# One ScalarE/TensorE/VectorE kernel for a diagonal LSTM: first chain eleven steps ahead instead of one

### What does this kernel compute?

```python
v = (x - mean) / sqrt(var + 1e-5)            # group norm over 4 channels x 64 x 64, per image
xs = skew(v)                                  # row i shifted right by i: W = 64 columns become 127
i_s = einsum('oi,bihw->bohw', w_is, xs) + b_is
def step(carry, ist):                         # 127 steps, one diagonal each
    h, c = carry
    h_shift = pad(h, one row down)
    gates = ist + w_ss0 @ h_shift + w_ss1 @ h + b_ss
    o, f, i = sigmoid(gates[:3C]); g = tanh(gates[3C:])
    c = f * c + i * g
    h = o * tanh(c)
    return (h, c), h
out = x + unskew(scan(step, i_s))
```

### What does the change do?

Chain 0 makes its steps 0 to 10 ahead of (1, 0), and stays 11 steps ahead: (1, 0), (0, 11), (1, 1), (0, 12) to (1, 115), (0, 126), then (1, 116) to (1, 126) alone. The work on the second half's statistics is dealt out over units 0 to 10. ScalarE takes five images (four of the second half) with one pass of squares about a sampled shift, and TensorE sums their columns by float32 matmuls with the identity. The first block of outputs is stored, and block 3 loaded, ahead of image 14. Input products wait for each gate's sum on its own, and where two units of one chain follow each other, VectorE adds the last h to x before it writes the new one. CATCH_UP is STEPS, so `twice` holds for no unit. The diff, cut to its core:

```diff
-LEAD = 1
+LEAD = 11
+CATCH_UP = STEPS
 HALVES = 2
-SCALAR_STATS = (4, 9, 12)
+SAMPLE = 64
+SCALAR_STATS = (4, 9, 11, 12, 14)
 SLOT = 170
+EARLY = {14: 0}
...
 def plan_units():
 
-    units = [(0, t) for t in range(LEAD)]
-    for t in range(STEPS - LEAD):
-        units += [(1, t), (0, t + LEAD)]
-    return units + [(1, t) for t in range(STEPS - LEAD, STEPS)]
+
+    units, t = [(0, t) for t in range(LEAD)], 0
+    for ahead in range(LEAD, STEPS):
+        for _ in range(2 if ahead >= CATCH_UP and ahead - t > 1 else 1):
+            units.append((1, t))
+            t += 1
+        units.append((0, ahead))
+    return units + [(1, t) for t in range(t, STEPS)]
...
+def twice(u):
+
+    return u > LEAD and UNITS[u][0] == UNITS[u - 1][0] and u + 1 < len(UNITS) and UNITS[u + 1][0] != UNITS[u][0]
...
-            for m in range(B, NB):
-                load_image(m)
+            for m in range(B, NB + 1):
+                if m in EARLY:
+                    store(0, EARLY[m])
+                    load(0, EARLY[m] + XBUF)
+                if m < NB:
+                    load_image(m)
             for k in range(XBUF):
                 load(1, k)
             for c, t in UNITS:
                 k, i = place(t)
-                if i + 1 == BLOCKS[k][1]:
+                if i + 1 == BLOCKS[k][1] and not (c == 0 and k in EARLY.values()):
...
+            def late_chunks(count):
+
+                for n in range(early + taken[0], early + taken[0] + count):
+                    chunk_stats(n)
+                taken[0] += count
+
+            taken = [0]
             for n in range(CHUNKS):
                 chunk_stats(n)
             weight_scales()
@@ -518,21 +552,26 @@
                 k, i = place(t)
                 share = share_at(k, i)
                 cell_update(u, c, t)
+                if u > 0 and UNITS[u - 1][0] == c:
+                    add_x(c, t - 1)
                 if share:
                     normalise_first(c, k + 1, *share)
+                elif u < LEAD:
+                    late_chunks(1)
+                if u > 0 and UNITS[u - 1][0] == c:
+                    dve.wait_ge(s_out[c], added[c])
                 h_high(u, c, t)
                 if u > 0:
                     before, (kb, ib) = UNITS[u - 1][0], place(UNITS[u - 1][1])
                     if share_at(kb, ib):
                         split_low(before, kb + 1, *share_at(kb, ib))
-                if u > 0:
+                if u > 0 and UNITS[u - 1][0] != c:
                     add_x(*UNITS[u - 1])
                 h_low(u, c, t)
                 if share:
                     normalise_rest(c, k + 1, *share)
-                if u + 1 == LEAD:
-                    for n in range(early, early + late):
-                        chunk_stats(n)
+                if u < LEAD:
+                    late_chunks(late * (u + 1) // LEAD - taken[0])
...
+                    if g == F:
+                        last.then_inc(s_read_f, 1)
+                    if g == I:
+                        last.then_inc(s_read_i, 1)
...
+            def squares_piece(number, part):
+
+                m = SCALAR_STATS[number]
+                j, size = m % STAGES, H * W // HALVES
+                for piece in range(part * PIECES // HALVES, (part + 1) * PIECES // HALVES):
+                    act.wait_ge(s_stage[j][piece], 16 * (m // STAGES + 1))
+                shift_of = minus_shift[:, number:number + 1]
+                if part == 0:
+                    act.wait_ge(s_sums, sums_ready(nc.scalar.activation(
+                        junk(part, SAMPLE), image_ap(m, 0, SAMPLE), ACT.Identity, scale=-1.0 / SAMPLE,
+                        accum_out=shift_of)))
+                junk_used.append(sums_ready(nc.scalar.activation(
+                    junk(part, size), image_ap(m, part * size, size), ACT.Square, bias=shift_of,
+                    accum_out=squares[:, number, part:part + 1])))
+
+            def moments_piece(number):
+
+                m = SCALAR_STATS[number]
+                mean_of, second = moments[:, m, 0:1], power2[:, number, 0:1]
+                act.wait_ge(s_columns, number + 1)
+                mean_at = sums_ready(nc.scalar.activation(
+                    junk(0, SUB), banks[1][number % 3][:, 0:SUB], ACT.Identity, scale=1.0 / (H * W), accum_out=mean_of))
+                act.wait_ge(s_sums, junk_used[-1])
+                junk_used.append(mean_at)
+                nc.scalar.activation(squares[:, number, :], squares[:, number, :], ACT.Identity, scale=1.0 / (H * W),
+                                     accum_out=second).then_inc(s_stage_read[m % STAGES], CHUNKS)
+                act.wait_ge(s_sums, mean_at)
+                square_at = sums_ready(nc.scalar.activation(
+                    power2[:, number, 1:2], mean_of, ACT.Square, bias=minus_shift[:, number:number + 1]))
+                act.wait_ge(s_sums, square_at)
+                nc.scalar.activation(moments[:, m, 1:2], power2[:, number, 1:2], ACT.Identity, scale=-1.0,
+                                     bias=second).then_inc(s_act_moments, 1)
 
             def stats_piece(n):
-
-                m, pass_, part = SCALAR_STATS[n // (2 * HALVES)], n // HALVES % 2, n % HALVES
-                j, size = m % STAGES, H * W // HALVES
-                here, junk = image_ap(m, part * size, size), x_lo[:, 1, part, 0:size]
-                if pass_ == 0:
-                    for piece in range(part * PIECES // HALVES, (part + 1) * PIECES // HALVES):
-                        act.wait_ge(s_stage[j][piece], 16 * (m // STAGES + 1))
-                if n >= HALVES:
-                    act.wait_ge(s_sums, summed[-HALVES])
-                if pass_ == 0:
-                    last = nc.scalar.activation(junk, here, ACT.Identity, accum_out=sums[:, 0, part:part + 1])
+                number, part = divmod(n, HALVES + 1)
+                if part < HALVES:
+                    squares_piece(number, part)
                 else:
-                    last = nc.scalar.activation(junk, here, ACT.Square, bias=minus_mean[:, 0:1],
-                                                accum_out=sums[:, 1, part:part + 1])
-                if part + 1 < HALVES:
-                    summed.append(summed[-1] + 1)
-                    last.then_inc(s_sums, 1)
-                    return
-                link(last)
-                if pass_ == 0:
-                    link(nc.scalar.activation(sums[:, 0, :], sums[:, 0, :], ACT.Identity, scale=-1.0 / (H * W),
-                                              accum_out=minus_mean[:]))
-                    return
-                nc.scalar.activation(moments[:, m, 0:1], minus_mean[:], ACT.Identity,
-                                     scale=-1.0).then_inc(s_stage_read[j], CHUNKS)
-                nc.scalar.activation(sums[:, 1, :], sums[:, 1, :], ACT.Identity, scale=1.0 / (H * W),
-                                     accum_out=moments[:, m, 1:2]).then_inc(s_act_moments, 1)
-
-            summed = [0] * HALVES
+                    moments_piece(number)
...
+            nc.scalar.activation(early_sigmoid[:], down[:, 0:1], ACT.Sigmoid)
...
-                if u + 1 == LEAD:
-                    for n in range(early, early + late):
+                if u < LEAD:
+                    for n in range(early + late * u // LEAD, early + late * (u + 1) // LEAD):
                         stats_piece(n)
...
+            def column_sums(n):
+
+                number, part = divmod(n, CHUNKS)
+                m = SCALAR_STATS[number]
+                if n == 0:
+                    pe.wait_ge(s_ident, 1)
+                if part == 0 and number >= 3:
+                    pe.wait_ge(s_act_moments, number - 2)
+                if part % (CHUNKS // PIECES) == 0:
+                    pe.wait_ge(s_stage[m % STAGES][part // (CHUNKS // PIECES)], 16 * (m // STAGES + 1))
+                last = nc.tensor.matmul(banks[1][number % 3][:, 0:SUB], ident32[:], image_ap(m, part * SUB, SUB),
+                                        start=part == 0, stop=part + 1 == CHUNKS)
+                if part + 1 == CHUNKS:
+                    last.then_inc(s_columns, 1)
...
+            def sum_free(g, c, t):
+
+                before = POS[c, t - 1] + 1
+                if small(t) != small(t - 1):
+                    pe.wait_ge(s_read, before)
+                elif not small(t):
+                    if g == F:
+                        pe.wait_ge(s_read_f, LARGE[before])
+                    if g == I:
+                        pe.wait_ge(s_read_i, LARGE[before])
+                    if g == GT:
+                        pe.wait_ge(s_fig, LARGE[before])
+                    if g == O:
+                        pe.wait_ge(s_read, before)
+
             def input_products(c, t):
-                k, _ = place(t)
+                k, i = place(t)
+                if i == 0:
+                    pe.wait_ge(s_xlo[c], shares_to(k))
                 m, n = pixels(t), pixels(t) + left(c, t)
                 out = gate_sums(c, t)
```

(87 more changed lines are left out.)

### What did one profiled run look like?

How to read it: one execution, slowest core, us unless ns; L and a number is a source line. 1 busy time by engine, 2 the same in 40 slices (tenths; PEclk the granted TensorE clock), 3 DMA queues, 4 the chain that set the end, 5 groups by cost and what they waited for, 6 DMA issues and landing times.

```text
span 1155.4 us, 23270 instructions
## 1 busy us (share of the span) xinstructions
PE 1048.5 (91%) x9468; PEld 737.2 (64%) x9468; DVE 956.8 (83%) x2354; ACT 727.3 (63%) x1395; POOL 13.7 (1%) x13
## 2 busy tenths in 40 slices
PE   1006899999999999999999999999999999999997
PEld 1005899998776655555444444555566677899996
DVE  8697889988988887979696878687877877888887
ACT  2363568887766665656564656565666777788654
POOL 3000000000000000000000000000000000000000
PEclk9999999999999999999999999999999999999998
DMA  9991213221123031221302021203021122112110
GB/s 366 412 413 52 76 56 87 95 85 51 72 106 114 1 123 59 75 102 36 118 19 105 32 77 56 96 28 115 1 105 63 35 87 79 69 50 63 43 57 31
DMA packets 28475, 107.18 MB, mean 93 GB/s; under 512 B 4048, under 2 KB 6736, under 8 KB 27344
## 3 DMA queue, kind: packets, MB, share of 16 engines
q1 hardware_dynamic: 28368, 105.69, 25.2%
HBM read 70.06 MB, written 35.62 MB: 91 GB/s over the span
## 4 chain that ended last, share of the span: by engine, by line
PE 77%; DVE 13%; issue 5%; ACT 3%; DMA 2%; SPq 0%; POOLq 0%; POOL 0%; DVEq 0%
PE gate L745 34%; PE gate L731 25%; PE gate L749 8%; PE gate L751 8%; DVE h_hi L463 2%; ACT cell_g L588 2%; DVE stats L331 2%; DVE fio L450 1%; DVE cell_g L452 1%; DVE h_lo L474 1%; DMA stage<-in_x 1%; DVE h_out L468 1%; DVE x_lo L424 1%; DVE x_raw L492 1%; ACT x_norm L558 1%
## 5 line engine op out<-in xcount | busy, mean ns | idle before, releaser
L745 PE MATMUL gate<-h_hi,w_t 128*128 128x17 f16 (+62 forms) x4032 | 548.7, 275 | 9.5 <-DVE h_hi L463 4.4
L579 ACT ACTIVATE fio<-gate,bias,down 128x192 f32<-128x192 f32 (+53 forms) x510 | 305.6, 633 | 240.9 <-PE gate L751 238.6
L745 PEld LDWEIGHTS gate<-h_hi,w_t 128*128 128x128 f16 x4032 | 322.0, 98 | 150.0 <-DVE h_hi L463 10.0
L731 PE MATMUL gate<-x_hi,w_t 128*128 128x8 f16 (+31 forms) x2032 | 357.5, 273 | 0.0
L731 PE MATMUL gate<-x_lo,w_t 128*128 128x8 f16 (+31 forms) x1016 | 267.3, 273 | 0.0
L450 DVE TENSOR_TENSOR fio<-fio,cell_g 128x18 f32<-128x18 f32 (+63 forms) x254 | 176.5, 695 | 91.6 <-ACT cell_g L579 85.4
L749 PE MATMUL gate<-h_lo,w_t 128*128 128x17 f16 (+62 forms) x1008 | 243.3, 275 | 2.3 <-DVE h_lo L476 1.3
L751 PE MATMUL gate<-h_lo,w_t 128*128 128x17 f16 (+62 forms) x1008 | 243.1, 275 | 0.0
L731 PEld LDWEIGHTS gate<-x_hi,w_t 128*128 128x128 f16 x2032 | 177.3, 98 | 66.9
L463 DVE TENSOR_TENSOR h_hi<-fio,cell_g 128x9 f16<-128x9 f32 (+63 forms) x254 | 108.9, 429 | 78.1 <-ACT cell_g L588 74.3
L545 ACT CAST x_hi<-x_norm 128x192 f16<-128x192 f32 (+23 forms) x174 | 125.2, 719 | 61.5 <-DVE x_norm L408 45.5
(11 more groups left out here) (68 smaller groups left out, 391.4 us busy)
## 6 DMA issues: line engine op xcount, KB each, us to landing
stage<-in_x SPq DMA_DIRECT2D x48, 512.0 KB, 12.2
x_raw<-in_x SPq DMA_DIRECT2D x16, 512.0 KB, 14.8
x_raw<-in_x_diag SPq DMA_DIRECT2D x4, 1024.0 KB, 4.9
out_diag<-x_raw SPq DMA_DIRECT2D x4, 1024.0 KB, 3.8
x_raw<-in_x_diag SPq DMA_DIRECT2D x4, 960.0 KB, 4.6
out_diag<-x_raw SPq DMA_DIRECT2D x4, 960.0 KB, 3.7
x_raw<-in_x_diag SPq DMA_DIRECT2D x4, 896.0 KB, 4.5
out_diag<-x_raw SPq DMA_DIRECT2D x4, 896.0 KB, 3.5
```

Source lines behind the costliest of these rows:

```text
L579: last = nc.scalar.activation(out, banks[c][g][:, 0:n], func, bias=bias[:, g:g + 1], scale=down[:, 0:1])
L731: last = nc.tensor.matmul(out[g][:, 0:m], w_t[:, l, g, IS, :], moving, start=not small(t) and number == 0, stop=t == 0 and number == 2, sk ...
L745: nc.tensor.matmul(out[g], w_t[:, l, g, part, :], h_hi[:, c, a + shift:a + shift + n], start=False, stop=False, skip_group_check=True)
```

### How long did it take before?

| what | value |
|---|---|
| time, median of 3 | 1157.11 us (1156.35 to 1157.44) |
| the profiled execution's own time, its span | 1157.2 us, 1155.4 us |
| TensorE (PE) busy | 1048.5 us, 91%, 9468 matmuls |
| VectorE (DVE) busy | 956.8 us, 83% |
| ScalarE (ACT) busy | 727.3 us, 63% |
| granted TensorE clock, mean | 0.997 |
| chain that ended last, TensorE's share | 77% |

### Faster or slower?

The kernel needs nearly the same time, 0.49% more.

The change made the kernel slower: 1162.99 us median of 4 (1160.33 to 1163.88) against 1156.9 us (1156.35 to 1157.44), ratio 1.0049 with a 95% interval of [1.0036, 1.0061].

The account below looks back on a forecast made before the run. TensorE was taken to set the pace in the middle, its work there unchanged. Front -17, later second-chain start +5 and tail +8 sum to -4 us: 1153 us, range 1145 to 1161.

Parts of the forecast that it names:

- Front: Start of the kernel: ten small units of the first chain leave the stretch, at 1.7 us each, 17 us saved.
- Loading: Load phase: eleven units run among the late statistics, so the second chain starts 5 us late (0 to 9).
- the slow end: Load phase, f32 sums at 0.85 us: TensorE needs 27 us of sums and 13 us of units, against 29 us before.
- nearly even: VectorE in the load phase: loses 16 of 48 late chunks, 9.6 us, takes ten more units at 1.3 us or more.
- The f32 sums of 512 columns: TensorE in the load phase: 32 sums, estimated at two to four times the f16 time, 0.4 to 0.85 us each.
- the way to the other side: Load phase: f32 sums at 0.85 us or more, in-order waits on three engines, start 12 us late, 1160 us; slower 0.25.
- Tail: End of the kernel: the last 22 units take 39 us instead of 31.4 us in pairs, 8 us lost.
- The other half: Tail: eleven last units of the first chain join a loaded TensorE at an estimated 1.25 us each, 14 us.

### Why was the prediction wrong?

Forecast was 1153 us, 4 us faster, from three terms: 17 us saved where ten steps leave the front, 5 us lost by a later start of the second chain, 8 us lost in a tail where that chain runs alone. Measured was 6.1 us slower, 1162.99 us.

**The main cause.** The lead is paid for twice, and both prices together exceed what it saves. It saves 16.9 us. The second chain starts 9.4 us late in the profiled execution, and the lone tail costs 10.3 us: +2.8 us, where the spans of the profiled executions differ by +2.9. With the lead given back by doubled steps in the wide middle the second chain, after the same load phase, started 12.2 us late; with that start the sum is +5.6, close to the +6.1 of the medians. That the slower executions of the changed kernel start so late is likely and not shown. With the lead given back in the middle the kernel took 1152.1 us, 10.9 us less than the change and 5.0 us less than the kernel before; with a lead of one step and everything else of the change, 1158.0 us. So the new statistics and the finer waits cost under 1 us by themselves; what costs is running the steps among them, and the tail.

**Front: right.** Ten small steps at 1.7 us were to save 17 us. From the second chain's first tanh to the last tanh 1053.6 us passed before, and 1036.7 us with the lead and a tail in pairs: 16.9 us.

**Loading: the step that failed.** "I expect the second chain to start 5 us late (0 to 9)". It was 9.4 to 12.2 us. The range was also narrower than the working behind it: at the slow end that counted 27 us of sums and 13 us of units against 29 us, which is 11 us late. Of the parts of that step:
- VectorE was to do nearly even: ten more steps in, 16 chunks of statistics out. It was freed from 10.3 us (the chunks and two aggregations of 0.37 us), but was busy 6.3 us longer in all, so ten steps took about 16.6 us, 1.7 us each and not 1.3. Normalising blocks of 128 to 256 columns is part of them.
- The f32 sums of 512 columns, on TensorE, were put at 0.4 to 0.85 us. At full clock they took 0.94 us back to back (2.82 us for three at 86.26 us). Yet they hardly mattered: with one sum instead of eight for each image the kernel took 1162.2 us, and with block 3 in a buffer of its own as well this was worth 1.6 us. In both runs with fewer sums the granted clock was lower in parts of the load phase, so this is what the sums are worth after the clock has taken its share.
- Missed altogether: the early load of block 3 waits 8.3 us for a small store behind queued images. With a buffer of its own for that block the median fell by 1.9 us.
- Missed too: ScalarE. Its squares, 2.0 us a pass, stand in order between one step's tanh and the next step's gates, and its moments are what the second half's group statistics wait for last, which before waited for VectorE. With the wait for the store, seven of eight sums and half of VectorE's chunk columns (these worth 1.3 us) out of the way, the kernel took 1158.2 us, and squaring only a quarter of the columns gave another 3.4 us, 1154.8 us, the largest of these four parts. Even then the second chain started 4.2 us later than before.

Of the four gains the first three, 1.9, 1.6 and 1.3 us, are medians of runs whose intervals overlap, so their sizes are rough; the 3.4 us and the 8.2 us of all four together are clear of the noise.

So the busy time of each engine did not give the start. The steps share three in-order engines with pieces of other work, and one round, from tanh to tanh, took 3.5 to 4.5 us and once 5.7: ten rounds took 40.8 us (56.61 to 97.41), where the late statistics alone had taken 37.7 us before (53.3 to 91.0). No engine has to be full for that: with fewer sums and half chunks TensorE, VectorE and ScalarE were busy 7.0, 7.7 and 8.0 of the 10 us from 70 to 80, where a round still took 3.3 to 3.5 us, and 3.7 over all ten. The prediction had named, as the way to the other side, steps, sums and chunks that wait for each other in order on three engines, a start 12 us late and 1160 us. That is near what happened, but slower was given a chance of only 0.25, and the way was tied to slow f32 sums; the pass of squares and the wait for the store were not in it.

How the 9.4 us divide among squares, order and arrival stays open: the four edits were made one on top of the other, some figures depend on that order, and 4.2 us remain behind all four.

**Tail: right in kind, 2.3 us too small.** 8 us were forecast, 10.3 measured. ScalarE's timeline of the changed kernel gives the lone steps:

```profile
1126.75 0.28 ACT L631 ACTIVATE cell_g<-cell_g 128x96 f32<-128x96 f32 x1 [0.83 <-DVE cell_g L478]
...
1129.80 0.28 ACT L631 ACTIVATE cell_g<-cell_g 128x88 f32<-128x88 f32 x1 [0.69 <-DVE cell_g L478]
1131.27 0.33 ACT L607 ACTIVATE cell_g<-gate,down 128x80 f32<-128x80 f32 x1 [1.20 <-PE gate L848]
...
1132.62 0.27 ACT L631 ACTIVATE cell_g<-cell_g 128x80 f32<-128x80 f32 x1 [0.48 <-DVE cell_g L478]
...
1154.82 0.21 ACT L631 ACTIVATE cell_g<-cell_g 128x8 f32<-128x8 f32 x1 [0.44 <-DVE cell_g L478]
```

From 1126.75 to 1154.82 us eleven steps take 28.1 us and not 25: 3.05 us at 88 columns, 2.1 at 8. The estimate of 2.1 to 2.5 us a step was drawn from the narrowest pair, 2.05 us, and wide steps cost more: the five widest, all at full clock, took 13.9 us. The clock, at half from 1140.8 us, adds a little: the step of 48 columns took 2.75 us here and 2.43 in a run that was still at full clock there; the narrower ones were at half clock in every run with a lone tail. The other half, the eleven last steps of the first chain at an estimated 14 us, fits: 31.4 + 10.3 - 28.1 = 13.6 us.

### What carries over to other kernels?

When steps of a recurrence are moved under a load phase, price one full round of the step with every piece that stands between its parts on each in-order engine, not the sum of busy time; a long instruction of 2 us on the lightest engine can hold it. If one of two interleaved chains leads, give the lead back where units are wide, not at the narrow end: here that was the difference between 5.0 us gained and 6.1 us lost. A buffer that is to be reused while the queue is full of loads waits until its store has come through the queue (8.3 us here); a spare buffer takes that wait away.

### What did the runs show of the hardware?

The granted clock takes part. In the changed kernel it was at half, 1.2 GHz, for 17 us from 41.7 us after TensorE had been idle from 37 us on, again from 103.2 to 110.0 us around the group statistics, and from 1140.8 us to the end; before, in the tail, only from 1147.9 us. When the second chain starts, the wide step of the first pays for it. TensorE's timeline of the changed kernel, 97 columns and then 16:

```profile
108.16 1.51 PE L842 MATMUL gate<-h_hi,w_t 128*128 128x97 f16 x16
...
110.47 0.55 PE L842 MATMUL gate<-h_hi,w_t 128*128 128x16 f16 x16
```

At full clock sixteen such matmuls of 89 columns took 0.82 us at 94.34 us. The tail shows the same: 28.1 us with half clock from 1140.8 us, 29.1 us in the run with a buffer of its own, where it fell to half at 1136.3 us. Nearly the whole difference is in the two steps between: at 64 and 56 columns they took 2.64 and 2.63 us at full clock, 3.20 and 3.10 at half. The Trainium skill, TensorE: Matmul & The Clock Gate, Part 1, says that the default state is throttled and activity releases the throttle; the two stretches after idle time agree. The fall at 1140.8 us came after some 12 us of lone steps (the first chain's last tanh is at 1128.3 us), with TensorE busy 5.45 us of 10 from 1130 to 1140. In the load phase much the same work ran at either level: from 60 to 70 us TensorE was busy 5.90 us of 10 at a granted clock of 1.00 in the run with one sum and a buffer of its own, and 5.75 us of 10 at 0.50 in the run with half chunks as well.
